# Projections of q, k and v in a graph and expert network: one statistics pass, transposes ahead, edge work in parts

## The chip, the cores and the metric

The kernel runs on one core of a Trainium2 chip. The metric is the device time of one execution in microseconds (us). The core has five engines with queues of their own: PE (TensorE, matrix products), VectorE (DVE in the profile), ScalarE (ACT), GpSimd (POOL) and SyncE (SP, which here only issues DMAs). They meet at semaphores: an instruction raises one when it is done, and another queue stands still until the count is reached. A DMA raises its semaphore when its data has landed.

## The reference

6250 nodes with 256 values each, 100,000 edges with 64 features each, sorted by their target node.

```
h0 = layernorm(x)                       # no gain, no shift
xn = layernorm(h0) * g1 + b1            # a second norm of the same rows
q, k, v = xn @ Wq + bq, xn @ Wk + bk, xn @ Wv + bv          # 8 heads of 32
score[e] = q[dst] . (k[src] + ef[e] @ We + be) * scale * ew[e]
attn = softmax over the edges of each target node
h1 = h0 + alpha * (segment_sum(attn * v[src]) @ Wo + bo)
h1 = h1 + beta * (gelu(layernorm(h1) @ W1 + b1') @ W2 + b2')
x2 = x + h1
out = x2 + two_of_eight_experts(layernorm(layernorm(x2)))
```

The change touches only how h0, xn, q, k and v and the tables of the edges are made. The variance of h0 follows from that of x: with v the variance of a row of x and eps = 1e-5, the variance of h0 is v / (v + eps), and both norms together scale (x - mean) by 1 / sqrt(v (1 + eps) + eps * eps).

## The kernel before

The program has three stages. The first makes the rows of all nodes and the tables of the edges, and writes them to HBM. The second (edges) gathers k and v rows by edge with indirect DMAs from POOL and sums by target. The third does the node layers and the experts. The second stage's first loads wait for every store of the first (`rows_ready` on SP, and the same counts on POOL).

In the first stage the nodes are 49 tiles of 128 rows, in groups of four: groups 0 to 11 are full, group 12 has one tile of 106 rows. For one group:

- SP loads x into `xb` (one buffer, L458), after it has issued the store of h0 (`h0_out`, L491) which waits until VectorE has read `xb`.
- VectorE (`rows_normed`, L1302 to L1312) takes the statistics of four tiles, adds eps (`ve`), POOL raises that to the power -0.5 (`rstd`, L716), and VectorE scales four tiles into `h0`. `first_norm` does the same again on `h0`, giving `xn`. The gain g1 is multiplied into the weights once; the shift b1 goes through the weights into the bias.
- PE (`qkv_group`) transposes `xn` (8 transposes, L996) into PSUM banks 0 and 1, ScalarE copies them to `xT` (L826), and PE multiplies tile by tile with the 768 columns of Wq, Wv and Wk (8 matmuls a tile, L1021), into one of two PSUM places.
- VectorE adds the bias (`add_bias`, L1351) into one of two `qkv` buffers in SBUF, by the tile's parity. SP stores q (L497) and k with v (L498) from there. The add of tile t waits for both stores of tile t - 2.

VectorE's order in a group is: norm one of the next group, adds 0 and 1, norm two of the next group, adds 2 and 3. It is written out by hand, in a loop over groups 1 to 10; the other engines have loops as well. SP's order is: h0 store and x load, then the stores of four tiles.

Between group 0 and the loop VectorE does all the edge work (L1376 to L1420): it makes `epack` (eight values an edge, L1379 to L1404), the 16-bit targets, and the start of each of the 102 chunks of edges, with a few products of PE between (L1028). ScalarE issues the loads for it at the very start (L807 to L817), then five stores of zeros into padding rows (L818 to L821), and the stores of `epack` and `dst16` (L831, L832) once VectorE is done.

`steps.link` is an instruction followed by a wait for its own end; `steps.wait` waits for all that came before on VectorE.

Of the kernel before, what the change touches and what calls it, by code (L numbers as in the profile page):

```python
# [20 lines left out]
GROUPS = TILES // GT  # L21
GC = FF // P
# [58 lines left out]
def gnn_moe_program(nc, x, src, dst, ef, ew, Wq, bq, Wk, bk, Wv, bv, We, be, Wo, bo, g1, b1n, g2, b2n,  # L81
# [13 lines left out]
    with ExitStack() as ctx:  # L95
# [3 lines left out]
        def sem(name):  # L99
            return ctx.enter_context(nc.semaphore(name))  # L100
# [29 lines left out]
        half = sb("half", [P, GT])  # L130
# [5 lines left out]
        ve = sb("ve", [P, GT])  # L136
        rs = sb("rs", [P, GT])
# [18 lines left out]
        shift_cols = xT[:, :, 0:P]  # L156
# [57 lines left out]
        hot_e = [hots[:, (2 + u) * EC:(3 + u) * EC].rearrange("p (j n) -> p j n", j=CH) for u in range(2)]  # L214
        attn_T, x1_T, x3_T = (across_of(hots, j) for j in range(3))
# [77 lines left out]
        shift_ps = sem("shift_ps")  # L293
        pool_const = sem("pool_const")
# [126 lines left out]
        N_PROJ = 9  # L421
# [33 lines left out]
        def _(sp):  # L455
# [58 lines left out]
            qkv_out(GROUPS, 1)  # L514
# [173 lines left out]
        def _(pool):  # L688
# [72 lines left out]
            power = 2 * (GROUPS + 1)  # L761
# [40 lines left out]
        def _(act):  # L802

            act.wait_ge(pool_const, 10)
            for d_t, s_t in ((src_i, src), (dst_i, dst), (ews, ew)):
                v = flat(s_t[0:(P - 1) * RUN], P - 1)
                act.dma_start(d_t[0:A_SPLIT, :], v[0:A_SPLIT, :]).then_inc(edge_ld, 16)  # L807
                act.dma_start(d_t[A_SPLIT:P - 1, :], v[A_SPLIT:P - 1, :]).then_inc(edge_ld, 16)
                act.dma_start(d_t[P - 1:P, 0:TAIL], flat(s_t[(P - 1) * RUN:E], 1)).then_inc(edge_ld, 16)
            w0 = STEP - BACK + 1  # L810
            act.dma_start(dwin_i[1:NCH - 1, :], dst[w0:w0 + (NCH - 2) * STEP].rearrange("(c s) -> c s", s=STEP)[:, 0:BACK]).then_inc(edge_ld, 16)
            act.dma_start(dwin_i[NCH - 1:NCH, :], dst[w0 + (NCH - 2) * STEP:w0 + (NCH - 2) * STEP + BACK].rearrange("(o n) -> o n", o=1)).then_inc(edge_ld, 16)
            with nc.allow_non_contiguous_dma(reason="the edge before each run, once"):
                act.dma_start(dprev_i[1:P, 0:1], dst[RUN - 1:(P - 1) * RUN:RUN].rearrange("(p o) -> p o", o=1)).then_inc(edge_ld, 16)
            act.dma_start(weblk[0:ED, 0:DH], We).then_inc(edge_ld, 16)
            act.dma_start(weblk[ED:2 * ED, DH:2 * DH], We).then_inc(edge_ld, 16)
            act.dma_start(q_rows[ROWS:ROWS + P, :], zrow[:, 0:D]).then_inc(pad_stored, 16)  # L817
            act.dma_start(acc_rows[N:N + P, :], zrow).then_inc(pad_stored, 16)  # L818
            act.dma_start(acc_rows[N + P:ROWS + P, :], zrow[0:ROWS - N, :]).then_inc(pad_stored, 16)
            for t in range(2):  # L820
                act.dma_start(sum_rows[ROWS + t * P:ROWS + (t + 1) * P, :], zrow[:, 0:D]).then_inc(pad_stored, 16)  # L821


            def qkv_group(g, nt):
# [4 lines left out]
            qkv_group(0, GT)  # L829
            act.wait_ge(pack_ready, 1)  # L830
            act.dma_start(epack[:, :].rearrange("(p r) f -> p r f", p=P), pk).then_inc(pack_stored, 16)  # L831
            act.dma_start(dst16[:].rearrange("(p r) -> p r", p=P), d16).then_inc(pack_stored, 16)  # L832
            with act.Fori(1, GROUPS) as g:
                qkv_group(g, GT)
            qkv_group(GROUPS, 1)
# [156 lines left out]
        def _(pe):  # L992
# [8 lines left out]

            pe.wait_ge(shift_ready, 1)
            for c0, c1 in ((0, 512), (512, 3 * D)):
                for k in range(2):
                    last = nc.tensor.matmul(ps[:, 2 * 512 + c0:2 * 512 + c1], shift_cols[:, k, :], wqkv[:, k, c0:c1], start=k == 0, stop=k == 1)
            last.then_inc(shift_ps, 1)


            def qkv_group(g, nt):
                pe.wait_ge(xn_ready, g + 1)  # L1010
                transposes(xn, nt, 0).then_inc(xT_ps, 1)
                pe.wait_ge(xT_ready, g + 1)
                for t in range(nt):
                    n = g * GT + t
                    if not (isinstance(g, int) and g == 0 and t < 2):

                        pe.wait_ge(qkv_ready, n - 1)
                    o_ = (2 + 2 * (t % 2)) * 512
                    for c0, c1 in ((0, 512), (512, 3 * D)):
                        for k in range(2):  # L1020
                            last = nc.tensor.matmul(ps[:, o_ + c0:o_ + c1], xT[:, k, t * P:(t + 1) * P], wqkv[:, k, c0:c1],  # L1021
                                                    start=k == 0, stop=k == 1)
                    last.then_inc(qkv_ps, 1)

# [8 lines left out]
            with pe.Fori(1, GROUPS) as g:  # L1033
                qkv_group(g, GT)
# [838 lines left out]
```

## Time and profile before

| | us |
|---|---|
| median of 3 runs | 2333.81 (2333.72 to 2338.61) |
| the profiled execution | 2335.23 |
| its span (first to last record) | 2333.6 |
| end of the first stage: last kv store issued | 211.25 |
| VectorE busy, 100 to 130 us | 23.51 of 30 |
| PE busy, 100 to 130 us | 25.73 of 30 |

The span is what the profiler's records cover; the execution's time is 1.6 longer. Durations are from this one execution. A name in the rows is the tensor's: `norms` is the region that holds xb, h0, xn and xT, `early` holds the weights, the two qkv buffers and the bias, `h_rows` is the HBM tensor of h0, `hots` and `arena` are large regions of the second stage that the first stage uses for its own things. In a timeline row, the first number is the start, the second the duration (of several instructions merged, from the first's start to the last's end, with xN), and the bracket is the engine's idle time before it with what ended that. A row on SPq or ACTq is the issue of a DMA, not its transfer.

### The profile page before, as it was taken

What the parts mean: (1) busy time and instruction counts of PE and PEld (TensorE: products, weight loads), DVE (VectorE), ACT (ScalarE), POOL (GpSimd) and SP (SyncE); (2) the same over time, 40 slices, a digit from 0 to 9 for tenths busy, and PEclk for the clock granted to TensorE, in tenths of its full rate; (3) what the DMA queues carried; (4) which work ended last, traced back from release to release, by engine and by line L of the source; (5) the groups of instructions that cost most, each with busy time, mean ns of one, the idle gap of its engine ahead of it and who ended that gap; (6) DMA issues with size and microseconds to landing.
All of it is one profiled execution on the core that took longest, in us unless ns stands there. A gap on an engine that the chain in (4) does not pass through costs nothing.

```text
span 2333.6 us, 35763 instructions
## 1 busy us (share of the span) xinstructions
PE 2013.3 (86%) x9433; PEld 1628.5 (70%) x9433; DVE 1746.4 (75%) x3123; ACT 1112.8 (48%) x2116; POOL 1150.8 (49%) x1128
## 2 busy tenths in 40 slices
PE   4887788888888888888888869999999769999994
PEld 2555677677776677767676757777777658888883
DVE  5774899999999999999999974666666634444442
ACT  0001677767677777777777742222222123333331
POOL 1112776767666676666766700233333424444442
PEclk8998899999999999999999999999999879999997
DMA  5655888888888888888888821333332234444445
GB/s 176 231 187 192 288 284 263 258 259 262 257 265 253 266 263 256 259 260 263 257 260 262 259 84 57 101 119 127 106 101 86 89 95 74 73 74 73 73 72 139
DMA packets 243491, 427.18 MB, mean 183 GB/s; under 512 B 45183, under 2 KB 151576, under 8 KB 243017
## 3 DMA queue, kind: packets, MB, share of 16 engines
q0 software_dynamic: 86656, 242.19, 36.8%
q1 hardware_dynamic: 154392, 176.87, 24.2%
q10 hardware_dynamic: 2353, 7.04, 0.8%
q8 instruction: 41, 0.67, 0.1%
q14 instruction: 49, 0.40, 0.1%
HBM read 346.04 MB, written 86.34 MB: 185 GB/s over the span
## 4 chain that ended last, share of the span: by engine, by line
PE 47%; DVE 31%; issue 16%; POOL 2%; DMA 1%; DVEq 1%; ACT 0%; POOLq 0%; SPq 0%
PE ps L1268 8%; PE ps L1278 8%; PE ps L1097 8%; DVE arena L1530 7%; PE ps L1209 7%; DVE S L1534 7%; PE ps L1191 7%; DVE arena L1569 6%; DVE arena L1521 5%; PE ps L1176 2%; DVE Mm L1562 2%; PE ps L996 1%; PE ps L1258 1%; DVE Fm L1546 1%; PE ps L1204 1%
## 5 line engine op out<-in xcount | busy, mean ns | idle before, releaser
L756 POOL DMA_INDIRECT arena<-kv_rows,epk x816 | 786.6, 964 | 360.7 <-issue 242.0
L1130 PE MATMUL ps<-arena,hots 128*128 128x264 f32 x1632 | 421.9, 416 | 110.4 <-issue 105.0
L1130 PEld LDWEIGHTS ps<-arena,hots 128*128 128x128 f32 x1632 | 327.2, 206 | 181.9 <-issue 123.4
L1097 PE MATMUL ps<-q_win,hots 128*128 128x256 f32 x1632 | 393.7, 396 | 0.4 <-DVE arena L1530 0.4
L1097 PEld LDWEIGHTS ps<-q_win,hots 128*128 128x128 f32 x1632 | 314.1, 197 | 49.7 <-issue 3.9
L797 POOL DMA_INDIRECT sum_rows<-arena,to_node x112 | 191.8, 1713 | 248.0 <-DVE arena L1833 197.5
L716 POOL TENSOR_TENSOR rs<-ve,half 128x3 f32<-128x3 f32 (+3 forms) x60 | 54.1, 901 | 447.7 <-DVE ve L1642 278.9
L895 ACT ACTIVATE far_e<-iota,negrel 128x128 bf16<-128x128 f32 x816 | 248.8, 389 | 0.0
L1521 DVE TENSOR_TENSOR arena<-arena,ps 128x2048 f32<-128x2048 f32 x102 | 232.0, 2274 | 20.3 <-DMA arena<-kv_rows,epk 17.8
L1530 DVE TENSOR_TENSOR arena<-arena,ps 128x1024 f32<-128x1024 f32 x204 | 240.3, 1216 | 5.9 <-PE ps L1097 5.8
L986 ACT ACTIVATE arena<-ps,b_st 128x256 f32<-128x256 f32 x224 | 106.0, 473 | 272.4 <-PE ps L1268 272.4
L1534 DVE TENSOR_REDUCE S<-arena 128x64 f32<-128x2048 f32 x102 | 233.0, 2284 | 1.8
L1569 DVE TENSOR_TENSOR arena<-arena,ps 128x2048 f32<-128x2048 f32 x102 | 232.4, 2279 | 0.3 <-ACT ps L903 0.3
L888 ACT ACTIVATE hots<-far_n,ones 128x1024 f32<-128x1024 bf16 x102 | 222.2, 2179 | 3.9
L1268 PE MATMUL ps<-arena,hots 128*128 128x256 f32 x896 | 205.5, 383 | 1.3 <-ACT arena L978 1.3
L1278 PE MATMUL ps<-hots,arena 128*128 128x256 f32 x896 | 202.5, 379 | 0.0
L1268 PEld LDWEIGHTS ps<-arena,hots 128*128 128x128 f32 x896 | 172.0, 192 | 25.8 <-ACT arena L978 2.0
L1191 PE MATMUL ps<-hots,w 128*128 128x384 f32 (+1 forms) x544 | 179.9, 480 | 0.9 <-ACT hots L948 0.9
L1278 PEld LDWEIGHTS ps<-hots,arena 128*128 128x128 f32 x896 | 166.1, 190 | 20.3
L1829 DVE TENSOR_TENSOR arena<-ps,arena 128x512 f32<-128x512 f32 x56 | 38.7, 691 | 188.8 <-PE ps L1278 188.8
L1209 PE MATMUL ps<-w,arena 128*128 128x256 f32 x784 | 176.0, 381 | 0.0
L1209 PEld LDWEIGHTS ps<-w,arena 128*128 128x128 f32 x784 | 146.5, 190 | 18.5
(213 smaller groups left out, 2613.2 us busy)
## 6 DMA issues: line engine op xcount, KB each, us to landing
efb<-in_edge_attr SPq DMA_DIRECT2D x102, 256.0 KB, 4.7
dst_row<-dst SPq DMA_DIRECT2D x102, 256.0 KB, 4.6
arena<-xs_rows SPq DMA_DIRECT2D x56, 260.0 KB, 3.3
acc_rows<-osb SPq DMA_DIRECT2D x102, 132.0 KB
arena<-kv_rows,epk POOLq DMA_INDIRECT x816, 4.5
q_win<-q_rows SPq DMA_DIRECT2D x102, 128.0 KB, 3.6
kv_rows<-early SPq DMA_DIRECT2D x49, 256.0 KB, 2.3
arena<-in_L_ffn_W SPq DMA_DIRECT2D x16, 512.0 KB, 4.5
```

The lines of the kernel that those rows point to most:

```text
L756: pool.indirect_dma_start(kv[2 * r + u][:, j, :], None, kv_rows[:, :], bass.IndirectOffsetOnAxis(ap=epk[:, r, u, j, 0:1].bitcast(i32), axi ...
L895: ins = nc.scalar.activation(far_e[:, j * P:(j + 1) * P], iota[:, :], ACT.Abs, bias=negrel[:, r, u, j:j + 1])
L1097: last = nc.tensor.matmul(bank(Q_BANK + 2 * n, 2)[:, j * D:(j + 1) * D], hot_n[u][:, n * (CH // 2) + j, :], q_win[:, u, :], start=True, st ...
L1130: last = nc.tensor.matmul(bank(SEG_BANK)[:, 0:ACC], hot_e[u][:, j, :], kv[2 * r + u][:, j, 0:ACC], start=j == 0, stop=j == CH - 1)
L1191: last = nc.tensor.matmul(bank(4 + c % 2)[:, 0:n * P], w1[:, k, c * P:(c + 1) * P], x1_T[:, k, 0:n * P], start=k == 0, stop=k == 1)
L1209: last = nc.tensor.matmul(bank(6, 2)[:, t * D:(t + 1) * D], hid_nd[:, c, t * P:(t + 1) * P], w2[:, c, :], start=c == 0, stop=c == GC - 1)
L1268: last = nc.tensor.matmul(bank(c)[:, 0:MT], m1_st[i % 2][:, k, c * P:(c + 1) * P], xs_T[i % 2][:, k, :], start=k == 0, stop=k == 1)
L1278: last = nc.tensor.matmul(bank(5 + i % 2)[:, t * D:(t + 1) * D], hid[i % 2][:, c, t * P:(t + 1) * P], m2_st[i % 2][:, c, :], start=c == 0, ...
L1521: nc.vector.tensor_tensor(keys, keys, bank(EP_BANK)[:, u * CH * DH:(u + 1) * CH * DH].rearrange("p (j d) -> p j d", j=CH).unsqueeze(2) .to ...
L1530: nc.vector.tensor_tensor(keys, keys, bank(Q_BANK + 2 * n, 2).rearrange("p (j n) -> p j n", j=CH // 2), ALU.mult).then_inc(q_used, 1)
L1534: pairs.step(nc.vector.tensor_reduce(S[:, r, u * CH * H:(u + 1) * CH * H].rearrange("p (h j) -> p j h", h=H), kv[2 * r + u][:, :, D:2 * D] ...
L1569: nc.vector.tensor_tensor(values, values, weight_ps[:, u, :, :].unsqueeze(3).to_broadcast([P, CH, H, DH]), ALU.mult).then_inc(pv_done, 1)
```

## The change

There is now one statistics pass a group. From the same mean and variance VectorE makes two columns for each tile (variance + eps, and variance * (1 + eps) + eps * eps), POOL raises both to the power -0.5 in one instruction of 8 columns, and VectorE scales the four tiles of `xb` twice: into `xn` first, then into `h0`. PE transposes the next group before the last projection of the present one, into one of two buffers (`xT` and a piece of `hots`). The scaled weights are a copy in `hots`. The edge work is cut into eight parts, which follow the adds of groups 1 to 8; epack's stores are issued after ScalarE's copy of group 10, the edge loads after its copy of group 0, and the stores of zeros after that of group 1. SP stores tile 0's q and kv first, then h0, loads x, then stores tiles 1 to 3. All loops of this stage are written out.

```diff
-        half = sb("half", [P, GT])
+        half = sb("half", [P, 2 * GT])
...
-        ve = sb("ve", [P, GT])
-        rs = sb("rs", [P, GT])
+        ve = sb("ve", [P, 2 * GT])
+        rs = sb("rs", [P, 2 * GT])
...
+        xT_st = [xT, hots[:, 0:GT * D].rearrange("p (k n) -> p k n", k=2)]
+        w_in = hots[:, GT * D:GT * D + 6 * D].rearrange("p (k n) -> p k n", k=2)
+        shift_cols = hots[:, GT * D + 6 * D:GT * D + 6 * D + 2 * P].rearrange("p (k n) -> p k n", k=2)
...
-            def qkv_out(g, nt):
-                for t in range(nt):
-                    n = g * GT + t
-                    sp.wait_ge(qkv_ready, n + 1)
-                    sp.dma_start(q_rows[bass.ds(n * P, P), :], qkv[:, t % 2, 0:D]).then_inc(qkv_stored[t % 2], 16)
-                    sp.dma_start(kv_rows[bass.ds(n * P, P), :], qkv[:, t % 2, D:3 * D]).then_inc(qkv_stored[t % 2], 16)
+            def qkv_out(n):
+                sp.wait_ge(qkv_ready, n + 1)
+                sp.dma_start(q_rows[n * P:(n + 1) * P, :], qkv[:, n % 2, 0:D]).then_inc(qkv_stored[n % 2], 16)
+                sp.dma_start(kv_rows[n * P:(n + 1) * P, :], qkv[:, n % 2, D:3 * D]).then_inc(qkv_stored[n % 2], 16)
 
             h0_out(0, GT)
             x_tiles(xb, 1, GT, x_ld)
-            h0_out(1, GT)
-            x_tiles(xb, 2, GT, x_ld)
-            qkv_out(0, GT)
-            with sp.Fori(1, GROUPS - 2) as g:
-                h0_out(g + 1, GT)
-                x_tiles(xb, g + 2, GT, x_ld)
-                qkv_out(g, GT)
-            h0_out(GROUPS - 1, GT)
-            x_tiles(xb, GROUPS, 1, x_ld)
-            qkv_out(GROUPS - 2, GT)
-            h0_out(GROUPS, 1)
-            qkv_out(GROUPS - 1, GT)
-            qkv_out(GROUPS, 1)
+            for g in range(GROUPS):
+                qkv_out(g * GT)
+                h0_out(g + 1, group_tiles(g + 1))
+                if g + 1 < GROUPS:
+                    x_tiles(xb, g + 2, group_tiles(g + 2), x_ld)
+                for t in range(1, GT):
+                    qkv_out(g * GT + t)
+            qkv_out(GROUPS * GT)
...
-            with pool.Fori(0, GROUPS) as g:
-                rstd(2 * g, GT)
-                rstd(2 * g + 1, GT)
-            rstd(2 * GROUPS, 1)
-            rstd(2 * GROUPS + 1, 1)
+            for g in range(GROUPS + 1):
+                rstd(g, 2 * group_tiles(g))
...
+            def rows_across(g):
+                nt = group_tiles(g)
                 act.wait_ge(xT_ps, g + 1)
-                nc.scalar.copy(xT[:, :, 0:nt * P].rearrange("p k (t n) -> p t k n", n=P),
+                nc.scalar.copy(xT_st[g % 2][:, :, 0:nt * P].rearrange("p k (t n) -> p t k n", n=P),
...
+            for g in range(GROUPS + 1):
+                rows_across(g)
+                if g == 0:
+                    act.wait_ge(pool_const, 10)
+                    for d_t, s_t in ((src_i, src), (dst_i, dst), (ews, ew)):
...
+                if g == 1:
+                    act.dma_start(q_rows[ROWS:ROWS + P, :], zrow[:, 0:D]).then_inc(pad_stored, 16)
...
+                if g == PACKED:
+                    act.wait_ge(pack_ready, 1)
+                    act.dma_start(epack[:, :].rearrange("(p r) f -> p r f", p=P), pk).then_inc(pack_stored, 16)
...
+            def rows_across(g):
+                pe.wait_ge(xn_ready, g + 1)
+                if g >= 1:
+                    pe.wait_ge(xT_ready, g)
+                transposes(xn, group_tiles(g), 0).then_inc(xT_ps, 1)
+
+            def projections(g, t):
+                n = g * GT + t
+                pe.wait_ge(xT_ready, g + 1)
+                if n >= 2:
+                    pe.wait_ge(qkv_ready, n - 1)
+                o_ = (2 + 2 * (t % 2)) * 512
+                for c0, c1 in ((0, 512), (512, 3 * D)):
+                    for k in range(2):
+                        last = nc.tensor.matmul(ps[:, o_ + c0:o_ + c1], xT_st[g % 2][:, k, t * P:(t + 1) * P], w_in[:, k, c0:c1],
+                                                start=k == 0, stop=k == 1)
+                last.then_inc(qkv_ps, 1)
+
+            rows_across(0)
+            pe.wait_ge(w_scaled, 1)
+            projections(0, 0)
...
+            for g in range(GROUPS):
+                for t in range(1 if g == 0 else 0, GT - 1):
+                    projections(g, t)
+                rows_across(g + 1)
+                projections(g, GT - 1)
+                if g == FIRSTS:
...
-            def norm(src_t, nt):
-
+            def rows_stats(g):
+                nt = group_tiles(g)
+                dve.wait_ge(x_ld, 16 * (g + 1))
                 for t in range(nt):
-                    step(nc.vector.bn_stats(st[:, t, :], src_t[:, t, :]))
+                    step(nc.vector.bn_stats(st[:, t, :], xb[:, t, :]))
                 steps.wait(hold=True)
                 for t in range(nt):
                     step(nc.vector.bn_aggr(mv[:, t, :], st[:, t, :]))
                 steps.wait()
-                norms.step(nc.vector.tensor_scalar(ve[:, 0:nt], mv[:, 0:nt, 1], EPS, None, ALU.add))
+                step(nc.vector.tensor_scalar(ve[:, 0:nt], mv[:, 0:nt, 1], EPS, None, ALU.add))
+                steps.wait()
+                norms.step(nc.vector.tensor_scalar(ve[:, nt:2 * nt], mv[:, 0:nt, 1], 1.0 + EPS, EPS * EPS, ALU.mult, ALU.add))
+
...
+            def rows_normed(g):
+                nt = group_tiles(g)
                 dve.wait_ge(rstd_ready, norms.base + norms.n)
+                if g >= 1:
+                    dve.wait_ge(xT_ps, g)
                 for t in range(nt):
+                    ins = nc.vector.tensor_scalar(xn[:, t, :], xb[:, t, :], mv[:, t, 0:1], rs[:, nt + t:nt + t + 1], ALU.subtract, ALU.mult)
+                ins.then_inc(xn_ready, 1)
+                if g >= 1:
                     dve.wait_ge(h0_stored, 16 * g)
+                for t in range(nt):
+                    ins = nc.vector.tensor_scalar(h0[:, t, :], xb[:, t, :], mv[:, t, 0:1], rs[:, t:t + 1], ALU.subtract, ALU.mult)
+                ins.then_inc(h0_ready, 1)
                 dve.wait_ge(h0_ready, g + 1)
+
...
-            with dve.Fori(1, GROUPS - 1) as g:
-                steps.enter(g - 1, 22)
-                norms.enter(g - 1, 2)
-                rows_normed(g + 1, GT)
-                add_bias(g, (0, 1))
-                first_norm(g + 1, GT)
-                add_bias(g, (2, 3))
...
+            rows_stats(0)
+            dve.wait_ge(w_in_ld, 16 * N_W)
+            for k in range(2):
+                ins = nc.vector.tensor_scalar(w_in[:, k, :], wqkv[:, k, :], ln1[:, 0, k:k + 1], None, ALU.mult)
+            ins.then_inc(w_scaled, 1)
+            rows_normed(0)
...
+            for g in range(GROUPS):
+                rows_stats(g + 1)
+                add_bias(g, 0)
+                rows_normed(g + 1)
+                for t in range(1, GT):
+                    add_bias(g, t)
+                edge_setup(g)
+            add_bias(GROUPS, 0)
```

On VectorE, in the first groups before: the statistics and scalings of group 1's first norm, then two adds of group 0, the second norm, two more adds. (L1302 is bn_stats, L1351 the add, `norms` the region of xb, h0 and xn.)

```order
L1302 BN_STATS st<-norms 128x6 x4
L1305 BN_AGGR mv<-st 128x2 x4
L1307 TENSOR_SCALAR ve<-mv 128x4
L1312 TENSOR_SCALAR norms<-norms,mv,rs 128x256 x4
L1351 TENSOR_TENSOR early<-ps,early 128x768 x2
L1302 BN_STATS st<-norms 128x6 x4
L1305 BN_AGGR mv<-st 128x2 x4
L1307 TENSOR_SCALAR ve<-mv 128x4
L1312 TENSOR_SCALAR norms<-norms,mv,rs 128x256 x4
L1351 TENSOR_TENSOR early<-ps,early 128x768 x2
```

The same place on VectorE now, with the first part of the edge work behind it (L1308 is bn_stats, L1338 the add, L1323 makes xn and L1328 h0):

```order
L1308 BN_STATS st<-norms 128x6 x4
L1311 BN_AGGR mv<-st 128x2 x4
L1313 TENSOR_SCALAR ve<-mv 128x4
L1315 TENSOR_SCALAR ve<-mv 128x4
L1338 TENSOR_TENSOR early<-ps,early 128x768
L1323 TENSOR_SCALAR norms<-norms,mv,rs 128x256 x4
L1328 TENSOR_SCALAR norms<-norms,mv,rs 128x256 x4
L1338 TENSOR_TENSOR early<-ps,early 128x768 x3
L1346 CAST dwin<-dwin_i 102x35
```

Two adds stood between the two norms; now one add stands before both scalings and three behind them.

On SP before, one group: h0's store and the load of x, then q and kv of four tiles.

```order
L491 DMA h_rows<-norms 128x4x256
L458 DMA norms<-in_x 128x4x256
L497 DMA q_rows<-early 128x256
L498 DMA kv_rows<-early 128x512
L497 DMA q_rows<-early 128x256
L498 DMA kv_rows<-early 128x512
L497 DMA q_rows<-early 128x256
L498 DMA kv_rows<-early 128x512
L497 DMA q_rows<-early 128x256
L498 DMA kv_rows<-early 128x512
```

On SP now, one group, from the store of its tile 0 (L504 is q, L505 kv, L500 h0, L467 x):

```order
L504 DMA q_rows<-early 128x256
L505 DMA kv_rows<-early 128x512
L500 DMA h_rows<-norms 128x4x256
L467 DMA norms<-in_x 128x4x256
L504 DMA q_rows<-early 128x256
L505 DMA kv_rows<-early 128x512
L504 DMA q_rows<-early 128x256
L505 DMA kv_rows<-early 128x512
L504 DMA q_rows<-early 128x256
L505 DMA kv_rows<-early 128x512
```

Tile 0's stores moved ahead of h0 and x; tile 1's are now the first ones behind them.

## Rows read from the trace of the kernel before

**Rows 1.** Windows of the first stage; PEclk is the granted clock.
```profile
core 0: us, PE busy (x) PEld busy (x) DVE busy (x) ACT busy (x) POOL busy (x), PEclk, DMA share, GB/s
100.00:130.00 30.00, 25.73 (x91) 15.03 (x92) 23.51 (x68) 3.04 (x3) 4.03 (x4) 1.00 0.59 192
...
48.00:52.00 4.00, 0.88 (x4) 0.66 (x5) 3.76 (x14) 0.00 (x0) 0.00 (x0) 0.52 0.00 0
```

**Rows 2.** Chain of waits, end of the first stage: start, us, what.
```profile
211.25 2.12 DMA kv_rows<-early
```

**Rows 3.** Timeline, one period: start, us, engine, line, operation [idle before].
```profile
74.97 1.40 DVE L1302 BATCH_NORM_STATS2 st<-norms 128x6 f32<-128x256 f32 x4
...
76.47 0.38 DVE L1305 BATCH_NORM_AGGREGATE mv<-st 128x2 f32<-128x6 f32 x4
...
76.88 0.17 DVE L1307 TENSOR_SCALAR ve<-mv 128x4 f32<-128x4 f32 x1
...
77.13 1.01 POOL L716 TENSOR_TENSOR rs<-ve,half 128x4 f32<-128x4 f32 x1 [5.23 <-DVE ve L1307]
...
78.27 1.38 DVE L1312 TENSOR_SCALAR norms<-norms,mv,rs 128x256 f32<-128x256 f32 x4 [1.22 <-POOL rs L716]
...
79.86 0.39 SPq L491 DMA_DIRECT2D h_rows<-norms  x1
...
82.07 0.35 SPq L498 DMA_DIRECT2D kv_rows<-early  x1
...
86.49 2.01 DVE L1351 TENSOR_TENSOR early<-ps,early 128x768 f32<-128x768 f32 x2
...
86.63 1.09 PE L996 MATMUL ps<-ident,norms 128*128 128x128 f32 x8 [0.40 <-DVE norms L1312]
...
88.42 1.39 DVE L1302 BATCH_NORM_STATS2 st<-norms 128x6 f32<-128x256 f32 x4
...
88.90 10.58 PE L1021 MATMUL ps<-early,norms 128*128 128x512 f32 x32 [1.18 <-ACT norms L826]
```

**Rows 4.** Line L498, window 82 to 82.5: the one kv store.
```profile
DMA to landing us min/median/max: 4.4/4.4/4.4
```

**Rows 5.** Line L498, window 88 to 88.5: the one kv store.
```profile
DMA to landing us min/median/max: 2.0/2.0/2.0
```

**Rows 6.** Timeline, last full period.
```profile
186.58 1.81 DVE L1351 TENSOR_TENSOR early<-ps,early 128x768 f32<-128x768 f32 x2
...
194.03 1.98 DVE L1351 TENSOR_TENSOR early<-ps,early 128x768 f32<-128x768 f32 x2 [1.14 <-DMA kv_rows<-early]
```

**Rows 7.** Timeline, POOL on one tile.
```profile
196.89 0.55 POOL L716 TENSOR_TENSOR rs<-ve,half 128x1 f32<-128x1 f32 x1 [5.42 <-DVE ve L1307]
```

**Rows 8.** Timeline, the edge block's two ends on VectorE.
```profile
43.47 1.81 DVE L1351 TENSOR_TENSOR early<-ps,early 128x768 f32<-128x768 f32 x2
...
59.93 0.43 DVE L1302 BATCH_NORM_STATS2 st<-norms 128x6 f32<-128x256 f32 x1 [0.23 <-DVE slow_i L1420]
```

**Rows 9.** Timeline, the second group's x.
```profile
20.08 2.53 SPq L458 DMA_DIRECT2D norms<-in_x  x1
...
29.89 1.40 DVE L1302 BATCH_NORM_STATS2 st<-norms 128x6 f32<-128x256 f32 x4 [2.22 <-DMA norms<-in_x]
```

**Rows 10.** epack and h0 stores: issues (two), DMA 57 to 71 (two), 60 to 213.
```profile
57.46 0.34 ACTq L831 DMA_DIRECT2D epack<-arena  x1
...
64.83 0.40 SPq L491 DMA_DIRECT2D h_rows<-norms  x1
...
epack<-arena ACTq DMA_DIRECT2D x1, 3136.0 KB, 8.9
...
h_rows<-norms SPq DMA_DIRECT2D x1, 512.0 KB, 4.2
...
h_rows<-norms SPq DMA_DIRECT2D x10, 512.0 KB, 3.2
```

**Rows 11.** Timeline, PE's first work in the edge block.
```profile
51.12 0.76 PE L1028 MATMUL ps<-first_diag,ones 102*128 102x102 f32 x2 [7.89 <-DVE first L1392]
```

More of the change, by code:

```diff
@@ L21 @@
 GROUPS = TILES // GT
+FIRSTS, PACKED = 5, 10
 GC = FF // P
@@ L759, in _ @@
                 pair_slots(pool, slot)
-            power = 2 * (GROUPS + 1)
+            power = GROUPS + 1
             def scatter(g):
@@ L802, in _ @@
         def _(act):
[L804 to L821, printed above, removed]
@@ L1004, in _ @@
                 for k in range(2):
-                    last = nc.tensor.matmul(ps[:, 2 * 512 + c0:2 * 512 + c1], shift_cols[:, k, :], wqkv[:, k, c0:c1], start=k == 0, stop=k == 1)
+                    last = nc.tensor.matmul(ps[:, 6 * 512 + c0:6 * 512 + c1], shift_cols[:, k, :], wqkv[:, k, c0:c1], start=k == 0, stop=k == 1)
             last.then_inc(shift_ps, 1)
[L1009 to L1023, printed above, removed]
-            qkv_group(0, GT)
-            pe.wait_ge(first_ready, 1)
-            nc.tensor.matmul(bank(6)[:, 0:NCH], ones[0:NCH, :], first_diag[:, :], start=True, stop=True)
-            for f in range(3):
-                last = nc.tensor.matmul(bank(7)[0:1, f * P:f * P + NCH], first[:, f:f + 1], ident[0:NCH, 0:NCH], start=True, stop=True)
-            last.then_inc(first_ps, 1)
-            with pe.Fori(1, GROUPS) as g:
-                qkv_group(g, GT)
-            qkv_group(GROUPS, 1)
+            for g in range(GROUPS):
[4 more added lines that the diff above has]
+                if g == FIRSTS:
+                    pe.wait_ge(first_ready, 1)
+                    nc.tensor.matmul(bank(6)[:, 0:NCH], ones[0:NCH, :], first_diag[:, :], start=True, stop=True)
+                    for f in range(3):
+                        last = nc.tensor.matmul(bank(7)[0:1, f * P:f * P + NCH], first[:, f:f + 1], ident[0:NCH, 0:NCH], start=True, stop=True)
+                    last.then_inc(first_ps, 1)
+            projections(GROUPS, 0)
             pe.wait_ge(const_ld, 16 * N_CONST)
@@ L1362, in _ @@
             dve.wait_ge(shift_ps, 1)
-            step(nc.vector.tensor_tensor(bqkv[:, :], ps[:, 2 * 512:2 * 512 + 3 * D], bqkv[:, :], ALU.add))
-            for k in range(2):
-                step(nc.vector.tensor_scalar(wqkv[:, k, :], wqkv[:, k, :], ln1[:, 0, k:k + 1], None, ALU.mult))
-            steps.wait()
-            first_norm(0, GT)
-            rows_normed(1, GT)
-            add_bias(0, (0, 1))
-            first_norm(1, GT)
-            add_bias(0, (2, 3))
-            dve.wait_ge(pool_const, 10)
@@ L1384, in _ @@
-            step(nc.vector.tensor_scalar(same[:, :], dwin[:, :], dwin[:, BACK - 1:BACK], None, ALU.is_equal))
-            step(nc.vector.tensor_copy(first[:, 1:2], dwin[:, BACK - 1:BACK]))
-            link(nc.vector.tensor_scalar(first_diag[:, :], ident[0:NCH, 0:NCH], dwin[:, BACK - 1:BACK], None, ALU.mult))
-            link(nc.vector.tensor_reduce(first[:, 2:3], same[:, :], AX.X, ALU.add))
-            link(nc.vector.tensor_scalar(first[:, 3:4], iota_col[0:NCH, :], float(STEP), 1.0, ALU.mult, ALU.add))
@@ L1402, in _ @@
-            steps.wait()
-            step(nc.vector.tensor_scalar(pk[:, :, 3], pk[:, :, 3], -BIG, None, ALU.mult))
-            nc.vector.tensor_scalar(p8[:, :, 0, 6], p8[:, :, 0, 6], -BIG, None, ALU.mult).then_inc(pack_ready, 1)
-            dve.wait_ge(first_ps, 1)
-            w3 = row[0:1, :].rearrange("o (f c) -> o f c", f=3)
-            step(nc.vector.tensor_copy(windows[:, :, 0:2], bank(6)[:, 0:NCH].rearrange("p (k u) -> p k u", u=2)))
-            step(nc.vector.tensor_scalar(windows[:, :, 2:4], bank(6)[:, 0:NCH].rearrange("p (k u) -> p k u", u=2), iota_col[:, 0:1], -1.0, ALU.add, ALU.mult))
@@ L1423, in _ @@
[L1423 to L1435 removed]
+            link(nc.vector.tensor_tensor(bqkv[:, :], ps[:, 6 * 512:6 * 512 + 3 * D], bqkv[:, :], ALU.add))
```

174 lines of the change are left out of this document (88 added, 86 removed).

## The prediction

> **What bounds the kernel now.** I read the table of windows first. Up to 213 us the kernel makes q, k and v for all nodes; then the edge stage starts, whose text the change leaves alone. So only the length of the first stage counts. In a steady stretch of it PE works at 86% and the full clock, and the one place without PE work is the block of edge work around 50 us, where PE has 0.88 of 4.00 and the clock is at 0.52 [rows 1]. The end of the stage is a row of the chain of waits: the last kv store is issued at 211.25 and lands 2.12 later, at 213.37 [rows 2].
>
> The timeline then shows one period, from statistics at 74.97 to statistics at 88.42, 13.45 us [rows 3]. VectorE has h0 scaled at 79.65 (78.27 + 1.38). SP issues h0's store at 79.86, the next load of x behind it, and the kv store of tile 0 only at 82.07. VectorE starts the add of tile 2, which overwrites tile 0's buffer, at 86.49. The reader is to see that this is when tile 0's kv landed: 82.07 + 4.4 = 86.47 [rows 4]; one with nothing ahead of it lands in 2.0 [rows 5]. The 1 MB of h0 and x stand ahead in SP's queue. In the last full period VectorE waits openly for such a store, 1.14 [rows 6]. PE needs 10.58 + 1.09 (32 projection matmuls, 8 transposes) and 1.18 waiting for ScalarE's copy: nearly as long [rows 3]. So three things are equally late: PE, VectorE's two norms, and the stores.
>
> **The change, in the steady group.** Removed: the second statistics pass (2.08, as 74.97 to 77.05) and its round trip to POOL (1.22, as 77.05 to 78.27). Added: a second ve instruction behind a drain, 0.17 and, like the gap from the first's predecessor (76.47 + 0.38 to 76.88), 0.03: 0.20 [rows 3]. POOL's power grows from 4 columns to 8: 1.01 for 4 [rows 3] and 0.55 for 1 [rows 7] make 0.153 a column, so 1.62 for 8; ends 1.01 (width free) and 2.02 (twice); I take 1.62, which the two rows give. Both sets of four scalings now follow each other: 2.68 (1.38, and 1.30 more). The transposes and ScalarE's copy leave PE's chain, worth 1.18 and some 0.4 of starting late, if PE is what is late.
>
> It no longer is. The new order is add 0, scalings, adds 1, 2, 3. Add 1 stands where add 0 stood, right behind h0's end, and its q and kv follow h0 and x in SP's queue, as those of tile 0 did. Add 3 needs that buffer, nothing but add 2 is left to do meanwhile, and behind add 3 stand the next statistics.
>
> One period, from h0's end: the kv of tile 1 lands and lets add 3 go 6.84 later in the trace (79.65 to 86.49). SP's register instructions vanish with the loop, but what fills the time is data, so I give 0.24 for that: 6.60. Add 3 0.95; gaps 0.09; statistics to the second ve 2.08 + 0.20 = 2.28; POOL's round trip 0.08 + 1.62 + 0.13 = 1.83 (0.08 and 0.13 are the gaps around the row of 77.13; add 0, 0.95, lies inside); scalings 2.68. Sum 14.43, against 13.45. PE's side of the same stretch is 3.75 instead of 6.60 (add 1 0.95, a projection of 2.64, signals), so PE's gain counts for nothing.
>
> **The edge work.** Before, it is one block from add 3's end at 45.28 to 59.93: 14.65 with nothing beside it [rows 8]. After, its parts stand between add 3 and the next statistics, in the serial chain just summed; no part falls into the gap of some 4 us before add 3. All of it stays on the path: 14.7. What goes is the period after it, 15.04 long (59.93 to 74.97), since PE restarts at half clock.
>
> **The start.** The first projections no longer wait for the biases, but the second group's x lands late anyway: its load is issued at 20.08 behind SP's constants, and VectorE waits for it until 29.89 [rows 9]. Pad stores and edge loads move behind ScalarE's copies and leave the DMA engines somewhat freer, so I take 27.5 (ends 25.5 and 29.9, estimates from those two rows). Then 2.28 + 1.83 + 2.68 to h0's end at 34.3, 6.6 to the landing, 1.0 for the pad stores (0.54 MB), which now fall beside it (ends 0 and 1.4), and 0.95: group 0's adds end at 42.9, against 45.28.
>
> **Two more terms.** The last x (106 rows) stands ahead of tile 1's stores of group 10. There the same wait ended at 194.03, 7.45 after 186.58, instead of 6.84 [rows 6]: +0.6. And epack's store (3.1 MB), issued at 57.46 while no other data moved, goes to ScalarE's place behind group 10's copy, a microsecond after an h0 end. It takes 8.9 to land, so until 66.4; h0's store, issued at 64.83, landed in 4.2 instead of 3.2 [rows 10]. That is 1.0 lost in 1.5 of overlap; of the 6.6 some 4.5 will overlap: +3.0. Ends: 0 and 8.9.
>
> The Trainium skill (DMA: Bandwidth & Descriptors, "Queues, rings and completion order") lets each DMA engine take turns between the queues of SP and ACT, a packet at a time. By that rule SP's part of about 1.1 MB takes twice as long; rows 10, a little worse than half, agree.
>
> **The end.** From the end of group 10's adds: PE projects tiles 1, 2, 3 of group 11 and the last tile (4 x 2.64, transposes 0.3, signals 0.1), then add 0.96, 0.4 to the kv issue, 2.12 to land [rows 2]: 14.4.
>
> **Sum.** 42.9 + 10 x 14.43 + 14.7 + 0.6 + 3.0 + 14.4 = 219.9, against 213.4: +6.5. The profiled execution took 2335.23 (span 2333.6), so 2341.7; the median of the runs shown is 1.4 below it: 2340.3. The rest of the program shifts as a block.
>
> **Rivals.**
> *Faster, as the stores do not bind.* If tile 1's stores land before PE has tile 3 ready, the period is 3.75 + 7.83 = 11.58 and the sum 40.1 + 115.8 + 14.7 + 14.4 = 185.0 (the start 2.8 less by the same stretch): -28.4, or 2305. It decides at a landing under 3.8 from h0's end. For it: alone a kv lands in 2.0 [rows 5]. Against: behind h0 and x the same store takes 4.4 and is issued 2.4 after h0's end [rows 3, 4]. 11%.
> *Small terms at their low ends.* Landing 6.4, power 1.01, epack and pads free, x at 25.5: period 13.62, start 39.1; 39.1 + 136.2 + 14.7 + 0.6 + 14.4 = 205.0: -8.4, or 2325.4; half way there is no change. 21% for this and the stretch between.
> *PE falls to half clock.* With 11.7 of work in 14.4, or in up to 17.3 beside edge work, PE has gaps of 1 to 4 us. The trace shows 0.52 after an idle stretch of 7.89 [rows 1, 11], and the full clock through gaps of 1.18 [rows 3]. If it falls in each of the 8 groups with edge work, a projection doubles (+2.6) and half of that is seen: +10 more, 2351. 11%.
> The Trainium skill (TensorE: Matmul & The Clock Gate, "Part 1: The HAM clock gate") calls the throttled state the default, which activity releases; that speaks against a change with longer gaps, and is this rival.
> *The stores bind, as forecast:* 57%. Its own range is 2335 to 2347. The high ends (power 2.02: 4.0; epack 8.9: 5.9; x at 29.9: 2.4) add 12.3: 2353.
>
> **Numbers.** Predicted 2340.3. The range takes in the low ends of the second rival and nearly all of the high ends: 2325 to 2352. About 0.2%, 4.7 us, can be told from no change. Faster: the first rival and half of the second, 0.22. Same: the other half and the forecast's low edge, 0.19. Slower: 0.59.
>
> **What would show it.** Add 3 of each group waits for DMA kv_rows some 3 to 4 us; the period is 14.2 to 14.7 without edge work, and longer by each edge part's own time with it; add 0 hides beside the power; POOL's instruction takes 1.6; PE's clock stays near full; group 9's stores land late beside epack; the gathers start 5 to 8 us later. If add 3 waits for PE instead and the period is under 12.5, the forecast is wrong at its main step.

## The result, and the profile after

The changed kernel takes 2353.5 us (median of 4 runs, 2352.3 to 2355.6) beside 2334.8 (2333.7 to 2338.6) for the one before on the same chip: ratio 1.0079 [1.0063, 1.0095], slower by 0.8%. Forecast were 2340.3 in a range of 2325 to 2352. The direction is the one forecast, the size isn't: +18.8 instead of +6.5, and the time lies 1.5 above the range.

The profiled execution took 2352.3 (span 2350.9). The chain of waits, first stage (start, us, what):

```profile
19.01 13.13 DMA norms<-in_x
41.06 4.35 DMA kv_rows<-early
...
70.96 5.45 DMA kv_rows<-early
89.39 4.54 DMA kv_rows<-early
...
122.22 6.37 DMA kv_rows<-early
...
188.24 11.96 DMA kv_rows<-early
...
209.30 5.78 DMA kv_rows<-early
...
228.46 2.13 DMA kv_rows<-early
```

The last row answers to [rows 2]: the stage ends at 228.46 + 2.13 = 230.59 instead of 213.37, +17.2. The whole span grew by 17.3, and what follows took the same (2119.3 before and 2119.4 now, from the first load of epack to the end of the span), so all of the loss lies in this stage and the rest only shifts. Above it one store of kv in nearly every group is on the chain; before, such a store held VectorE up six times for 3.2 in all. VectorE's waits now, from 45 to 225 (us in total, times, longest):

```profile
DVE early L1338 <- DMA kv_rows<-early: 55.3, 10, 12.0
PE ps L1017 <- DVE early L1338: 42.5, 26, 8.1
DVE early L1338 <- PE ps L1017: 11.6, 5, 4.8
DVE norms L1323 <- POOL rs L718: 8.8, 10, 0.9
```

The add (L1338) waits 55.3 for stores, and PE, with its two PSUM places full, waits for that add. One undisturbed period answers to [rows 3] (start, us, engine, line, operation, [idle before]):

```profile
46.37 1.40 DVE L1308 BATCH_NORM_STATS2 st<-norms 128x6 f32<-128x256 f32 x4
...
48.87 0.17 DVE L1315 TENSOR_SCALAR ve<-mv 128x4 f32<-128x4 f32 x1
48.95 0.96 DVE L1338 TENSOR_TENSOR early<-ps,early 128x768 f32<-128x768 f32 x1
49.12 1.64 POOL L718 TENSOR_TENSOR rs<-ve,half 128x8 f32<-128x8 f32 x1 [12.86 <-DVE ve L1315]
...
50.79 1.38 DVE L1323 TENSOR_SCALAR norms<-norms,mv,rs 128x256 f32<-128x256 f32 x4 [0.88 <-POOL rs L718]
...
52.09 1.38 DVE L1328 TENSOR_SCALAR norms<-norms,mv,rs 128x256 f32<-128x256 f32 x4
...
53.50 0.37 SPq L500 DMA_DIRECT2D h_rows<-norms  x1
53.50 1.82 DVE L1338 TENSOR_TENSOR early<-ps,early 128x768 f32<-128x768 f32 x2
...
53.91 0.51 SPq L467 DMA_DIRECT2D norms<-in_x  x1
...
54.61 2.82 PE L1017 MATMUL ps<-hots 128*128 128x512 f32 x8 [0.86 <-DVE early L1338]
...
55.55 0.51 SPq L505 DMA_DIRECT2D kv_rows<-early  x1
...
57.26 2.74 PE L1017 MATMUL ps<-hots,norms 128*128 128x512 f32 x8
...
60.06 0.96 DVE L1338 TENSOR_TENSOR early<-ps,early 128x768 f32<-128x768 f32 x1 [4.73 <-PE ps L1017]
```

The kv store of tile 1, issued at 55.55:

```profile
DMA to landing us min/median/max: 4.4/4.4/4.4
```

The row at 60.06 is worth a second look. The profile names PE as the releaser, but PE ended tile 3 at 57.43 (54.61 + 2.82); what ends at 60.00 is the projection of the next group's tile 0, which add 3 doesn't read. The store landed at 55.55 + 4.4 = 59.95. Both signals came within 0.1, and the name fell on the wrong one. So it is in group 8, whose add 3 (176.16) is put down to PE after 4.78, while the chain has the store there: 9.5 of the 11.6 under PE's name above belong to the stores.

The second x and epack answer to [rows 9, 10]:

```profile
19.01 3.94 SPq L467 DMA_DIRECT2D norms<-in_x  x1
...
32.24 1.41 DVE L1308 BATCH_NORM_STATS2 st<-norms 128x6 f32<-128x256 f32 x4 [8.85 <-DMA norms<-in_x]
```

```profile
188.18 0.36 ACTq L835 DMA_DIRECT2D epack<-arena  x1
...
188.24 0.48 SPq L505 DMA_DIRECT2D kv_rows<-early  x1
...
200.29 0.96 DVE L1338 TENSOR_TENSOR early<-ps,early 128x768 f32<-128x768 f32 x1 [12.04 <-DMA kv_rows<-early]
```

x lands at 32.2, and the kv store issued beside epack takes 12.0.

### The profile page after: what moved, and what is told of

Same layout as the page of the kernel before. It is cut to its first block, busy times and chain, and to the rows that moved or that the text cites. A ratio compares the mean times of both kernels' runs of the same rounds, so it can differ in the third digit from the quotient of the medians.

```text
span 2350.9 us, 35145 instructions
## 1 busy us (share of the span) xinstructions
PE 2015.6 (86%) x9433; PEld 1627.8 (69%) x9433; DVE 1726.2 (73%) x3025; ACT 1112.9 (47%) x2117; POOL 1144.1 (49%) x1115
## 3 DMA queue, kind: packets, MB, share of 16 engines
q10 hardware_dynamic: 2353, 7.04, 0.8%
## 4 chain that ended last, share of the span: by engine, by line
PE 47%; DVE 34%; issue 10%; DMA 4%; POOL 2%; SPq 1%; DVEq 1%; ACT 0%; POOLq 0%
PE ps L1273 8%; PE ps L1283 8%; PE ps L1102 8%; DVE arena L1510 7%; PE ps L1214 7%; DVE S L1514 7%; PE ps L1196 7%; DVE arena L1549 6%; DVE arena L1501 5%; DMA kv_rows<-early 2%; PE ps L1181 2%; DVE Mm L1542 2%; PE ps L997 1%; PE ps L1017 1%; PE ps L1263 1%
## 5 line engine op out<-in xcount | busy, mean ns | idle before, releaser
L718 POOL TENSOR_TENSOR rs<-ve,half 128x3 f32<-128x3 f32 (+2 forms) x47 | 49.1, 1045 | 470.9 <-DVE ve L1622 278.8
```

## The experiments

Three theories. S: tile 1's kv store, behind 1 MB of h0 and x in SP's queue, lands late and holds add 3, and with it the serial chain. V: the chain is VectorE's and POOL's own work, and the store lands beside it. B: what counts is how many bytes move, not their order. Diffs are against the changed kernel. Times are medians of at least four runs, but for e9, which has one; they come from several chips, on which the kernel before took 2334.0 to 2335.3, and the ratio is to it on the same chip. The stage's end is the landing of the last kv store in the one trace of each kernel. The rest of the program varies between kernels by 9 in the profiled executions (from the first load of epack to the end of the span: 2114.7 to 2123.9), so a stage's end is the cleaner figure for this stage. It has a scatter too: in the six traces that share the changed kernel's start (changed, e1, e2, e3, e5, e9) the second statistics begin between 31.8 and 33.8.

| | time | to the kernel before | stage ends |
|---|---|---|---|
| before | 2334.8 | 1 | 213.4 |
| changed | 2353.5 | 1.0079 [1.0063, 1.0095] | 230.6 |
| e1 four buffers | 2325.0 | 0.9958 [0.9941, 0.9974] | 201.7 |
| e2 adds two and two | 2320.9 | 0.9946 [0.9930, 0.9963] | 198.3 |
| e3 epack at group 8 | 2347.2 | 1.0049 [1.0032, 1.0066] | 227.6 |
| e4 edge loads first | 2351.6 | 1.0076 [1.0059, 1.0093] | 227.8 |
| e5 SP's order alone | 2328.7 | 0.9974 [0.9961, 0.9986] | 206.6 |
| e6 x before constants | 2346.6 | 1.0047 [1.0030, 1.0063] | 224.5 |
| e7 e2 + e3 + e6 | 2311.7 | 0.9908 [0.9891, 0.9924] | 189.0 |
| e8 epack in four | 2319.1 | 0.9933 [0.9916, 0.9949] | 197.2 |
| e10 e7 + four buffers | 2313.9 | 0.9906 [0.9889, 0.9922] | 189.8 |

### e1: four buffers for q, k and v instead of two

```diff
+        more = arena[:, o:o + 6 * D].rearrange("p (r n) -> p r n", r=2)
+        qkv_st = [qkv[:, 0, :], qkv[:, 1, :], more[:, 0, :], more[:, 1, :]]
...
-        qkv_stored = [sem("qkv_stored0"), sem("qkv_stored1")]
+        qkv_stored = [sem(f"qkv_stored{j}") for j in range(4)]
```

> The changed kernel with four q/k/v buffers in SBUF instead of two, so that the add of a tile waits for the stores of the tile four before it; order, bytes and instructions are the same. Theory S (the stores of tile 1 stand in SP's queue behind h0 and x, and add 3 needs their buffer): add 3 waits for PE only, 3.8 after h0's end instead of 6.6 to 8.5; the next late thing is x's load, some 5 after h0's end, so a period of 12 to 12.6 instead of 14.4 and more, over ten groups 20 to 27 less: 2327 to 2334. Theory B (the DMA engines are full, any order of the same bytes takes as long): the wait moves to x's load and the period stays at 14 or more: 2348 or more. Theory V (VectorE's serial chain of one statistics pass, power and eight scalings is the cost): 2350 or more.

Measured: 2325.0, the stage ends 28.9 earlier. No wait for a kv store is left from 45 to 199; what add 3 waits for is PE, 2.1 instead of 4.7:

```profile
DVE arena L1340 <- PE ps L1019: 28.2, 14, 2.7
...
DVE early L1340 <- PE ps L1019: 1.6, 1, 1.6
```

The time is 2 under S's range. One wait moved on to x, as S had it, but only beside epack: 8.4. The instructions of VectorE are the same, and so are the bytes. The statistics that open the rounds of groups 1 and 9 start at 45.08 and 153.47; less 14.63 of edge work, that is 11.7 a period. The first rival of the prediction had 11.58 for a period whose stores don't bind.

### e2: adds 0 and 1 before the scalings

```diff
-                qkv_out(g * GT)
+                for t in range(2):
+                    qkv_out(g * GT + t)
...
-                for t in range(1, GT):
+                for t in range(2, GT):
...
-                add_bias(g, 0)
+                for t in range(2):
+                    add_bias(g, t)
...
-                for t in range(1, GT):
+                for t in range(2, GT):
```

> The changed kernel with adds 0 and 1 before the scalings and adds 2 and 3 behind them; SP stores tiles 0 and 1 before h0, loads x, then stores tiles 2 and 3. Two buffers as before. Theory S: tile 1's stores leave ahead of h0 and land in 2 to 3, add 3 no longer waits for them, and the period is 12 to 12.7: 2327 to 2335. Theory B: 2348 or more, since the bytes are the same. Theory V: the same as the changed kernel, 2351 to 2355, since VectorE runs the same instructions.

Measured: 2320.9, 6 under S's range. One period on SP and at add 3 on VectorE:

```profile
116.84 0.44 SPq L504 DMA_DIRECT2D q_rows<-early  x1
117.33 0.46 SPq L505 DMA_DIRECT2D kv_rows<-early  x1
119.54 0.37 SPq L500 DMA_DIRECT2D h_rows<-norms  x1
119.95 0.51 SPq L467 DMA_DIRECT2D norms<-in_x  x1
```

```profile
122.41 0.96 DVE L1339 TENSOR_TENSOR early<-ps,early 128x768 f32<-128x768 f32 x1 [1.91 <-PE ps L1018]
```

Tile 1's kv is issued at 117.33, ahead of h0 and x, and add 3 goes at 122.41. With the same instructions and the same bytes in another order the stage ends 32.3 earlier: B falls, and V as far as it speaks of the work and not of its order (e5 leaves VectorE's order alone). Besides, add 1 now fills POOL's power, which left 0.88 open in each group.

### e3: epack's store two groups earlier

```diff
-FIRSTS, PACKED = 5, 10
+FIRSTS, PACKED = 5, 8
```

> The changed kernel with the stores of epack and dst16 issued behind ScalarE's copy of group 8 (as soon as they are packed, at about 163, between two of SP's bursts) instead of group 10's (at 188, on top of SP's burst). Theory S with place: the 3.1 MB run alone for most of their 8.9, and the period that lost 7.4 (21.8 without its edge part, against 14.4) loses 1 to 3: 2347 to 2350. Rival (the bytes cost the same wherever they are put in this stage): 2352 to 2355.

Measured: 2347.2, as expected. epack lands 9.9 after its issue. Two stores of one group, those of tiles 0 and 1 of group 8, share the delay, and adds 2 and 3 wait for them:

```profile
176.61 0.96 DVE L1338 TENSOR_TENSOR early<-ps,early 128x768 f32<-128x768 f32 x1 [4.89 <-DMA kv_rows<-early]
...
180.46 0.96 DVE L1338 TENSOR_TENSOR early<-ps,early 128x768 f32<-128x768 f32 x1 [2.90 <-DMA kv_rows<-early]
```

This period loses 3.0 (17.4 without its edge part, against 14.43) where the changed kernel's lost 7.4. So epack's cost depends on what it meets. The trace's stage ends only 3.0 earlier because its second statistics began 1.5 later (33.74), which the edit can't have done; the timed runs are 6.3 shorter.

### e4: the edge loads at the start, as before the change

```diff
+            act.wait_ge(pool_const, 10)
+            for d_t, s_t in ((src_i, src), (dst_i, dst), (ews, ew)):
...
-                if g == 0:
-                    act.wait_ge(pool_const, 10)
-                    for d_t, s_t in ((src_i, src), (dst_i, dst), (ews, ew)):
```

> The changed kernel with one part undone: ScalarE issues the edge loads at the very start again, as before the change; the stores of zeros stay behind the copy of group 1. Theory (the edge loads, issued from 13 on, take turns with x's load and hold it until 32.2): x lands at 28.5 to 30, group 0's adds end 2 to 4 earlier, 2349.5 to 2351.5. Rival (SP's own queue of constants decides when x lands): no change, 2352.5 to 2355.

Measured: 2351.6, at the edge of the expectation, two below the changed kernel and not clear of the scatter, so the evidence is the trace. x(1) has landed by 28.60, at least 3.6 earlier, and VectorE is held by the bias up to then:

```profile
27.61 0.96 DVE L1406 TENSOR_TENSOR early<-ps,early 128x768 f32<-128x768 f32 x1 [13.63 <-PE ps L1026]
28.60 1.40 DVE L1307 BATCH_NORM_STATS2 st<-norms 128x6 f32<-128x256 f32 x4
```

The stage ends 2.8 earlier. 28.6 lies clear of the 31.8 to 33.8 of the six traces with the edge loads beside x: those loads, moved by the change onto x's time, are what made x later than before.

### e5: SP's order alone

```diff
-                qkv_out(g * GT)
-                h0_out(g + 1, group_tiles(g + 1))
+                for t in range(2):
+                    qkv_out(g * GT + t)
...
+                h0_out(g + 1, group_tiles(g + 1))
```

SP now stores tiles 0 and 1, loads x, and stores h0 behind it. VectorE's program is the changed kernel's.

> The changed kernel with SP's order alone changed: tile 1's stores go ahead of x's load and h0's store (then x before h0); VectorE is as in the changed kernel. Theory S (the place in SP's queue behind h0 and x): add 3 waits for PE, 3.8 after h0's end; x's load starts a microsecond later and becomes the late thing, landing 6 to 7 after h0's end, so a period of 12.9 to 13.6 instead of 14.4 to 16.3: 2338 to 2346. Rivals B (the same bytes take as long) and V (VectorE's chain): 2350 or more.

Measured: 2328.7, 9 under S's range, since x hardly came late. VectorE's waits from 46 to 204:

```profile
DVE early L1339 <- PE ps L1018: 26.3, 12, 3.1
...
DVE early L1339 <- DMA kv_rows<-early: 12.4, 3, 10.3
```

SP's order alone takes 24.0 off the stage and makes the kernel faster than the one before. V falls here: VectorE's program is untouched. Of the waits for a store, 10.3 is the one beside epack.

### e6: h0's store and the load of x ahead of SP's constants

```diff
+            h0_out(0, GT)
+            x_tiles(xb, 1, GT, x_ld)
...
-            h0_out(0, GT)
-            x_tiles(xb, 1, GT, x_ld)
```

> The changed kernel with h0's first store and the second load of x issued before SP's fifteen loads of constants for the later stages. Theory: the wait of 8.85 for x before the second statistics (until 32.2) goes; they start behind the first bias at 23.4, so group 0's adds end 7 to 9 earlier and PE does not fall to half clock there: 2344 to 2347. Rival (the DMA engines are full until 32 whatever the order, and tile stores now wait behind the constants): 2351 to 2355.

Measured: 2346.6, as expected; the second group's statistics start at 23.23 instead of 32.24. Of these 9.0 the stage keeps 6.1, since group 0's stores then wait behind the constants, 3.19 and 4.17 at adds 2 and 3.

### e7: the adds two and two, epack at group 8, x first

The three edits of e2, e3 and e6 together.

> The changed kernel with three edits together: two adds on either side of the scalings, epack's stores behind the copy of group 8, and h0's first store and x's second load ahead of SP's constants. If the three terms add up: 2320.9 less 7 to 10 for the start (statistics of group 1 from 33.8 to 23.5) and 3 to 6 for epack: 2305 to 2311. If they hide behind one another (the DMA engines then being the limit): 2315 or more.

Measured: 2311.7 (2306.1 to 2314.4), just above what was expected, and the fastest version: 22 below the kernel before, 42 below the changed one. What it still waits for on VectorE, from 30 to 187:

```profile
DVE early L1338 <- PE ps L1017: 20.8, 12, 2.4
...
DVE early L1338 <- DMA kv_rows<-early: 12.3, 3, 5.6
DVE st L1308 <- DMA norms<-in_x: 11.0, 6, 3.1
```

### e8: as e7, with epack stored in four parts

The edits of e2 and e6, and each of the groups 8 to 11 stores 32 partitions of epack, 0.8 MB.

```diff
+                    p0 = PACKED.index(g) * (P // 4)
+                    act.dma_start(epack[:, :].rearrange("(p r) f -> p r f", p=P)[p0:p0 + P // 4], pk[p0:p0 + P // 4]).then_inc(pack_stored, 16)
```

> As the kernel with three edits, but epack is stored in four parts of 0.8 MB behind the copies of groups 8, 9, 10 and 11, the 16-bit targets with the last. Theory (what costs is 3.1 MB at once on top of one of SP's bursts; a quarter fits into the free part of each period): 2 to 5 less than the kernel with three edits, 2301 to 2307. Rival (the bytes cost the same in parts): within 1 of the kernel with three edits.

Measured: 2319.1, a miss: worse than e7 by 7.4. A part doesn't take a quarter of the whole. The four stores:

```profile
DMA to landing us min/median/max: 5.6/6.6/7.0
```

The whole takes 8.9 with little beside it [rows 10]. As far as landings tell, four parts disturb for longer in all, and VectorE waits 4.7 and 6.7 for x in two groups.

### e9: 150 idle instructions on PE, one run

A question that the trace after raised: in two groups (2 and 5) the store took 5.5 and 6.4 to land, in the others 4.3 to 4.6. In both, the DMA records of the stretch hold a transfer of the instruction queue q8 and end in a slow tail; from 118 to 130 (GB/s in 40 slices, queues, issues with us to landing):

```profile
GB/s 389 369 62 0 0 0 0 0 0 0 218 352 341 300 317 164 154 89 143 140 263 369 369 389 403 386 379 423 393 355 96 14 20 20 27 27 20 0 0 0
...
q8 instruction: 1, 0.02, 0.5%
...
kv_rows<-early SPq DMA_DIRECT2D x2, 256.0 KB, 6.3
```

If it is the fetch of PE's written-out program, more instructions ahead on PE move it.

```diff
+            for _ in range(150):
+                pe.nop(nofuse=True)
```

> The changed kernel with 150 empty instructions in PE's queue between the products of the shift and the projections of group 0, where PE waits some 10 us for VectorE anyway. Theory F (tile 1's kv store lands 1 to 2 later, 5.5 and 6.4 instead of 4.5 after its issue, in the two periods, groups 2 and 5, in which a DMA of the instruction queue runs beside SP's burst; the instructions fetched are PE's, since its loops are written out now): 150 more shift every later fetch of PE's, so the slow landings move to other groups, with the instruction DMAs beside them, and the time stays within 3 of the changed kernel. Rival A (the slow landings belong to these groups' addresses in HBM): they stay at groups 2 and 5 while the instruction DMAs move. Rival D (the fetches are VectorE's or SP's): neither moves.

Measured, in one run: 2355.3. Nothing moved: the instruction transfers and the slow landings (5.5 and 6.4) stay in groups 2 and 5, the other groups up to 8 at 4.3 to 4.5. So nothing speaks for PE's code, though one run with one number of instructions doesn't rule it out. Whether another engine's code or the addresses written are the cause, stays open; that the two go together in each of the traces of the changed kernel, e3 and e9 is no proof. Transfers of another instruction queue (q14) lie beside groups 4 and 8 of the changed kernel, and there the store took its usual 4.5. The loop of the kernel before shows landings of 4.2 to 4.5 and no transfer of q8 beside them.

### e10: e7 with four buffers

```diff
-FIRSTS, PACKED = 5, 10
+FIRSTS, PACKED = 5, 8
...
+        qkv_st = [qkv[:, 0, :], qkv[:, 1, :], more[:, 0, :], more[:, 1, :]]
```

All of e7's edits, and the buffers of e1.

> The kernel with three edits (adds two and two, epack at group 8, x first; stage end at 189.0 in its trace) with four q/k/v buffers as well. Its VectorE still waits 12.3 us for kv stores, in three places beside the constants, epack and the last x, and 11.0 for x. If the buffers take away the first without adding to the second: 4 to 10 less, 2302 to 2308. Rival (the waits move to x, since the DMA engines are what is busy there): within 3 of 2311.7.

Measured: 2313.9, no gain over e7; the rival (within 3) is right. The waits for kv, 12.3 in e7, are gone, and others took their place, from 30 to 187:

```profile
DVE arena L1340 <- PE ps L1019: 24.5, 12, 2.4
...
DVE st L1310 <- DMA norms<-in_x: 14.1, 6, 4.9
```

With 2.6 more in `early`, VectorE waits 27.1 for PE instead of 20.8, and 14.1 for x instead of 11.0; most of the rest is time at an add for which the profile shows no releaser. Once the store no longer binds, PE and the load of x do, PE more than the rival had it.

## Why the prediction was right in direction and wrong in size

Step by step, with the stage's end as the sum (219.9 forecast, 230.6 measured).

- **The mechanism held.** From h0's end to add 3: 6.59 (53.47 to 60.06), forecast 6.60. The clean period is 14.56 (end of group 0's add 3 at 46.46 to that of group 1's at 61.02), forecast 14.43. In the later groups the rest of the period took 7.7 instead of 7.83, and the wait was the longer part. e1, e2 and e5 take the wait away in three ways (more buffers, an earlier add, another order on SP), and each takes 24 to 32 off the stage. The forecast's own difference between the two cases was 34.9.
- **POOL's power** of 8 columns takes 1.64 (1.67 at most), forecast 1.62, with add 0 hidden beside it.
- **The edge work** stays on the path in all eight parts: 1.13, 3.12, 1.47, 2.24, 1.58, 1.76, 1.01 and 2.32, together 14.63, forecast 14.7. The gap of 4 to 5 before add 3 is not used by it.
- **The tail** takes 14.46 (216.13 to 230.59), forecast 14.4; group 10's period with the last x 14.88, forecast 15.03.
- **The start failed: 46.5 instead of 42.9, +3.6.** The step "Pad stores and edge loads move behind ScalarE's copies and leave the DMA engines somewhat freer, so I take 27.5 (ends 25.5 and 29.9...)" had the wrong sign. The edge loads were moved from before x's load to beside it. x(1) landed at 32.2, 4.7 after the forecast and beyond the late end, and the issue on SP took 3.94 instead of 2.53 [rows 9]. e4 puts the loads back and x has landed by 28.6. I had counted what the move frees and not what it lands on. Some of the miss was given back by luck: the 1.0 for the stores of zeros cost nothing, since the kv store beside them landed in 4.3 and add 3 came 6.53 after h0's end (38.97 to 45.50) instead of 7.6; so 4.7 less 1.1 make the 3.6.
- **epack failed: 7.4 instead of 3.0, +4.4.** The step "That is 1.0 lost in 1.5 of overlap; of the 6.6 some 4.5 will overlap: +3.0". Group 9's period is 21.81. The DMA records from 186 to 202 show why half speed was the wrong share (queues: packets, MB, share; issues):

```profile
q10 hardware_dynamic: 288, 3.41, 50.0%
q1 hardware_dynamic: 1632, 1.84, 35.5%
...
epack<-arena ACTq DMA_DIRECT2D x1, 3136.0 KB, 11.9
kv_rows<-early SPq DMA_DIRECT2D x3, 256.0 KB, 12.0
```

ScalarE's queue (q10) moved 11.8 KB a packet (3.41 MB in 288), SP's (q1) 1.1 KB (1.84 MB in 1632). The kv store landed 0.1 after epack (188.24 + 12.0 and 188.18 + 11.9), at a load of 0.97 of the engines: it landed only when nearly all of the 3.1 MB were through. At half of the 377 GB/s of that stretch (the windows below), the 0.9 MB of x, q and kv in SP's queue would have taken about 5, an estimate. Turns by the packet, as the Trainium skill has it (DMA: Bandwidth & Descriptors, "Queues, rings and completion order"), would give some ten bytes of epack for each of SP's, if the profile's packets are those of the rule. With that the trace agrees in direction; how exactly the turns went it doesn't show, and no run changed the size of a packet. The prediction named the rule and applied it as if the packets were of one size. The high end of its term (8.9) did hold the 7.4; e3, with epack elsewhere, lost 3.0.
- **Slow landings, put at nothing: +2.9** over the eight other periods (118.3 instead of 8 x 14.43), of it 1.8 in group 5 and 0.9 in group 2, the two with the landings of 6.4 and 5.5. Their cause is open (e9).

3.6 + 4.4 + 2.9, less 0.2 on the last x and the edge work, are the 10.7 by which the sum was short. The other 1.7 of the 18.8 is how the profiled executions stand to the medians: the profiled pair is 17.1 apart.

**The rivals.** That the stores don't bind came true only where e1, e2 and e5 changed the kernel. Of the small terms landing and power came out as forecast in a clean group, the stores of zeros at their low end, epack near its high end and x's landing beyond its own. The range stopped at 2352, below the 2353 that the prediction's own high ends add up to, and it had no term for the slow landings. PE's clock did fall, in places (granted clock in the third column from the end):

```profile
136.00:140.00 4.00, 4.00 (x15) 2.90 (x14) 3.79 (x9) 0.04 (x1) 0.00 (x0) 0.61 0.39 133
188.00:200.00 12.00, 5.30 (x18) 2.83 (x16) 0.26 (x1) 1.01 (x1) 0.00 (x0) 0.88 0.97 377
200.00:204.00 4.00, 2.60 (x3) 1.18 (x4) 3.53 (x12) 0.00 (x0) 0.47 (x1) 0.50 0.55 202
```

After PE had been idle behind epack it ran at half clock, the 1.2 GHz level, but it wasn't what VectorE waited for longest: group 6's period, in which the 0.61 lies, is 16.04, 1.58 of that edge work, so 14.46, and group 10's is 14.88. That rival's price was near nothing here.

**What the change was worth without its order.** The parts that save work are good: with e2's order of adds the same single statistics pass and the transposes ahead end the stage 15.0 before the old kernel, and with the start and epack moved 24.4 before it. Where one add and the stores stand in their queues cost 32 and turned that gain into a loss.

## What to carry to other kernels

When a producer is moved in an order, look at what its store stands behind in its queue, and at which later instruction needs the buffer: a short store right behind 1 MB took 4.4 instead of 2.0 and held a serial chain once a group. A large store in rows of many KB beside a queue of small packets should be priced at nearly its whole length, not at half (here 7.4 of 8.9), unless it can be put where few stores are waited for (3.0). And a transfer that is moved must be priced at the place where it lands, not only at the one that it leaves.

## What the runs showed of the hardware that was not expected

- A quarter of epack from 32 of the 128 partitions (0.8 MB) took 5.6 to 7.0 to land, all of it (3.1 MB) 8.9 with little beside it and 9.9 to 11.9 beside other transfers (e3, e7, changed).
- In two groups of the written-out stage (changed kernel, e3, e9) the kv store landed 1.0 to 1.9 later than its like, with one transfer of the instruction queue q8 of 20 KB beside it; in group 5 the tail ran at 14 to 27 GB/s. 150 more instructions on PE did not move it in one run.
- The releaser named for a wait on two semaphores can be the one that rose last by 0.05, and not the one that a reader would expect; the store's own landing decides.
